# ScalarE issues the transfers of an operand's high part, SyncE those of its low part

**Profile.** How to read it: one execution, slowest core, us unless ns; L and a number is a source line. 1 busy time by engine, 2 the same in 40 slices (tenths; PEclk the granted TensorE clock), 3 DMA queues, 4 the chain that set the end, 5 groups by cost and what they waited for, 6 DMA issues and landing times.

```text
span 990.4 us, 21425 instructions
## 1 busy us (share of the span) xinstructions
PE 853.1 (86%) x5954; PEld 730.6 (74%) x5954; DVE 692.9 (70%) x2500; ACT 587.4 (59%) x2559; POOL 204.7 (21%) x293
## 2 busy tenths in 40 slices
PE   2357689989898989999898989899998989888767
PEld 1246577978787878779697878778797878677665
DVE  2726486877877786968778787868787777856523
ACT  2535456675666757665766667566767657653521
POOL 4001021212131222212121312222121213121202
PEclk9567788989897989988998989899898989788757
DMA  6654726383746545463836565354738364504100
GB/s 202 85 65 64 83 42 82 54 107 56 93 56 85 70 70 67 64 81 53 106 54 86 63 85 71 63 65 66 86 54 106 54 90 59 74 14 50 26 1 11
DMA packets 78995, 68.35 MB, mean 69 GB/s; under 512 B 12904, under 2 KB 78960, under 8 KB 78960
## 3 DMA queue, kind: packets, MB, share of 16 engines
q1 hardware_dynamic: 78960, 67.94, 50.5%
HBM read 13.12 MB, written 4.19 MB: 17 GB/s over the span
## 4 chain that ended last, share of the span: by engine, by line
PE 58%; DVE 13%; issue 8%; DMA 7%; SPq 6%; ACT 4%; POOL 3%; DVEq 1%; POOLq 0%; ACTq 0%
PE attended L1204 9%; PE turned_e L1204 9%; PE attended L1169 8%; PE bank L1071 8%; PE bank L1059 7%; DMA qs<-q_split 6%; PE turned_e L1153 5%; SPq L310 5%; PE scores L1135 4%; ACT space L510 3%; PE attended L1181 3%; PE small L1119 2%; DVE stats L707 2%; DVE h L718 2%; POOL rstd L407 2%
## 5 line engine op out<-in xcount | busy, mean ns | idle before, releaser
L510 ACT ACTIVATE space<-scores,nmax 128x128 f32<-128x128 f32 x1024 | 363.1, 389 | 71.2 <-DVE nmax L774 39.1
L510 ACT ACTIVATION_READ_ACCUMULATOR space<-scores,nmax 128x1 f32 x1024 | 234.4, 229 | 0.0
L774 DVE CUSTOM_DVE_ANT_0 scores<-scores,mask 128x128 f32<-128x128 f32 x512 | 132.7, 324 | 95.6 <-PE scores L1135 95.5
L1169 PEld LDWEIGHTS attended<-v,space 128*128 128x128 f32 x1024 | 129.9, 199 | 2.2 <-issue 0.9
L1169 PE MATMUL attended<-v,space 128*128 128x16 f32 x1024 | 129.6, 259 | 0.5 <-issue 0.5
L1204 PE MATMUL turned_e<-w_experts,turned_h 128*128 128x512 f32 x384 | 115.9, 434 | 2.2 <-DVE space L796 2.2
L1204 PE MATMUL attended<-w_experts,turned_h 128*128 128x512 f32 x384 | 112.2, 415 | 0.0
L724 DVE TENSOR_REDUCE nmax<-scores 128x4 f32<-128x512 f32 x128 | 86.2, 674 | 31.9 <-PE scores L1101 31.8
L450 POOL TENSOR_TENSOR space<-space 128x256 f32<-128x256 f32 x112 | 82.1, 733 | 118.7 <-ACT space L565 109.2
L1101 PE MATMUL scores<-qs,ks 96*128 96x256 f32 x256 | 72.2, 372 | 30.1 <-ACT space L510 16.5
L1204 PEld LDWEIGHTS turned_e<-w_experts,turned_h 128*128 128x128 f32 x384 | 75.3, 210 | 24.5 <-issue 8.1
(11 more groups left out here) (107 smaller groups left out, 1467.9 us busy)
## 6 DMA issues: line engine op xcount, KB each, us to landing
qs<-q_split SPq DMA_DIRECT2D x192, 128.0 KB, 6.4
ks_in<-k_split SPq DMA_DIRECT2D x96, 128.0 KB, 4.9
ks<-k_split SPq DMA_DIRECT2D x96, 128.0 KB, 4.9
x_in<-in_x SPq DMA_DIRECT2D x16, 256.0 KB, 2.7
c_in<-in_ctx SPq DMA_DIRECT2D x16, 256.0 KB, 6.0
out<-space SPq DMA_DIRECT2D x16, 256.0 KB, 4.9
space<-in_L_ffn_expert_weights SPq DMA_DIRECT2D x2, 1024.0 KB, 10.0
w_tok<-w_row SPq DMA_DIRECT2D x64, 4.0 KB
```

The source lines that it names most:

```text
L510: last = nc.scalar.activation(e[:, u % SLOTS, hh, b, :], scores[:, u % 2, col:col + P], ACT.Exp, bias=nmax[:, u, hh * PAIR + b:hh * PAIR + ...
L774: last = nc.vector.tensor_tensor_reduce(block, block, mask[:], 1.0, MASKED, ALU.add, ALU.min, nmax2[:, u, s:s + 1])
L1169: last = nc.tensor.matmul(attended[:, at:at + HD], e2_t[:, u % 2, hh, b, :], v2[:, b, e * HD:(e + 1) * HD], start=True, stop=True)
```

**Starting point.**

| what | value |
|---|---|
| time, median of 3 (lowest to highest) | 989.78 us (986.69 to 991.92) |
| the profiled execution: its time, its span | 992.25 us, 990.4 us |
| TensorE busy (matmuls) | 853.1 us, 86% |
| VectorE busy | 692.9 us, 70% |
| ScalarE busy | 587.4 us, 59% |
| GpSimd busy | 204.7 us, 21% |
| granted TensorE clock, mean | 0.863 |
| transfers of q_split, k_split | 192 + 96 + 96 of 128 KB, all issued by SyncE |
| chain that ended last | PE 58%, DVE 13%, issue 8%, DMA 7%, SPq 6%, ACT 4%, POOL 3% |

**Reference program.**

```python
def attention(xq, xkv, Wq, bq, Wk, bk, Wv, bv):      # 16 heads of 16 channels
    Q, K, V = xq @ Wq + bq, xkv @ Wk + bk, xkv @ Wv + bv
    ...
x = x + self_attention(_layernorm(x)) @ Wo1 + bo1    # softmax over the queries; its sum over the keys weights the query's own row of V
x = x + cross_attention(_layernorm(x), ctx) @ Wo2 + bo2   # masked to |i - j| <= 64
x = x + ffn(_layernorm(x))                           # top 2 of 8 experts, weighted
```

**Change tried.** ScalarE waits for its own rounding and then issues the four transfers that read the high part. SyncE issues the two that read the low part, after VectorE as before. The counts that the readers wait for are the same. The same call of `lay_high` stands behind each of the four roundings.

```diff
--- before.py
+++ after.py
@@ -269,6 +269,11 @@
         def channels(name, c):
             return bank[:, bank_of(name), c * TOK2:(c + 1) * TOK2].rearrange("p (b t) -> p b t", b=PAIR)
 
+        def rows_of(target, b, j):
+            at = b * ROWS + j * HD
+            rows = target[at:at + HD, b] if len(target.shape) == 4 else target[at:at + HD]
+            return rows.bitcast(F32)
+
         def pipeline(eng, iteration):
 
             for i in range(FIRST):
@@ -299,35 +304,32 @@
                              experts[:, c * P:(c + 1) * P, :].rearrange("e p n -> p e n")).then_inc(experts_in, 16)
             sp.wait_ge(zeros_ready, 2)
 
-            def lay_heads(g, n, split, done, target, freed, count=UNITS):
+            def lay_low(g, n, split, done, target, freed, count=UNITS):
 
                 wait_alone(sp, bank_emptied, done)
                 wait_alone(sp, freed, count * g)
-                for j, part in enumerate(SPLIT_PART[n[0]]):
-                    for b in range(PAIR):
-                        at = b * ROWS + j * HD
-                        rows = target[at:at + HD, b] if len(target.shape) == 4 else target[at:at + HD]
-                        sp.dma_start(rows.bitcast(F32), split[:, part, b].bitcast(F32))\
-                            .then_inc(laid[n], 16)
+                j = SPLIT_PART[n[0]].index(1)
+                for b in range(PAIR):
+                    sp.dma_start(rows_of(target, b, j), split[:, 1, b].bitcast(F32)).then_inc(laid[n], 16)
 
             def iteration(i):
                 gp, gs, gc, ge = i - PROJECT, i - SELF, i - CROSS, i - EXPERTS
 
                 def lay_k2():
                     if active(i, CROSS):
-                        lay_heads(gc, "k2", k_split, order(i, "k2") + 1, ks2, cross_scored)
+                        lay_low(gc, "k2", k_split, order(i, "k2") + 1, ks2, cross_scored)
 
                 def lay_q2():
                     if active(i, CROSS):
-                        lay_heads(gc, "q2", q_split, order(i, "q2") + 1, qs2, cross_scored)
+                        lay_low(gc, "q2", q_split, order(i, "q2") + 1, qs2, cross_scored)
 
                 def lay_k1():
                     if active(i, PROJECT):
-                        lay_heads(gp, "k1", k_split, order(i, "k1") + 1, ks1_in, k1_laid, 1)
+                        lay_low(gp, "k1", k_split, order(i, "k1") + 1, ks1_in, k1_laid, 1)
 
                 def lay_q1():
                     if active(i, PROJECT):
-                        lay_heads(gp, "q1", q_split, order(i, "q1") + 1, qs1, self_scored)
+                        lay_low(gp, "q1", q_split, order(i, "q1") + 1, qs1, self_scored)
 
                 def load_context():
 
@@ -502,6 +504,15 @@
                                                 bias=bcol[:, B_AT[name], c:c + 1])
                 last.then_inc(bank_rounded, 1)
 
+            def lay_high(i, g, n, split, target, freed, count=UNITS):
+
+                act.wait_ge(bank_rounded, order(i, n, rounded=True) + 1)
+                wait(act, freed, count * g)
+                for j, part in enumerate(SPLIT_PART[n[0]]):
+                    if part == 0:
+                        for b in range(PAIR):
+                            nc.scalar.dma_start(rows_of(target, b, j), split[:, 0, b].bitcast(F32)).then_inc(laid[n], 16)
+
             def exps(maxed, exped, g, u, nmax, e, total, sign):
                 act.wait_ge(maxed, UNITS * g + u + 1)
                 for hh in range(2):
@@ -597,11 +608,13 @@
                     if active(i, CROSS):
                         wait(act, laid["k1"], MOVES * 16 * (min(i, NG) if isinstance(i, int) else i))
                         high_biased(i, "k2", k_split)
+                        lay_high(i, gc, "k2", k_split, ks2, cross_scored)
 
                 def high_q2():
                     if active(i, CROSS):
                         wait(act, laid["q1"], MOVES * 16 * (min(i, NG) if isinstance(i, int) else i))
                         high_biased(i, "q2", q_split)
+                        lay_high(i, gc, "q2", q_split, qs2, cross_scored)
 
                 def high_h3():
                     if active(i, EXPERTS):
@@ -618,6 +631,7 @@
                         else:
                             wait(act, laid["q1"], MOVES * 16 * gp)
                         high_biased(i, "q1", q_split)
+                        lay_high(i, gp, "q1", q_split, qs1, self_scored)
 
                 def high_k1():
                     if active(i, PROJECT):
@@ -626,6 +640,7 @@
                         else:
                             wait(act, laid["k1"], MOVES * 16 * gp)
                         high_biased(i, "k1", k_split)
+                        lay_high(i, gp, "k1", k_split, ks1_in, k1_laid, 1)
 
                 def high_o1():
                     if active(i, SELF):
```

**Effect.** The edit cost 14.1% of the run time.

The changed kernel takes 1131.36 us at the median (1130.36 to 1132.66, 4 runs) against 990.85 us for the kernel before (4 runs): ratio 1.1413, 95% interval 1.1372 to 1.1454. It is 140.5 us slower, far above the range of 1012 to 1062 us.

What follows compares the result with a forecast made beforehand. The prediction took the chain to run mostly on TensorE, busy 86%, passing through ScalarE's exponentials in each round. Its sum: 990 + 52 (full rounds) + 8 (partly filled) - 8 (earlier landing) - 2 (clock) = 1040 us, range 1012 to 1062.

Steps and rivals of the forecast that it cites:

- the price of one issue: On ScalarE, as on SyncE's queue: 606 ns per issue, so four issues are 2.4 us per operand.
- The issues can't hide behind ScalarE's own arithmetic: At each operand, issues wait for the rounding just ahead and the exponentials stand behind them; 2.4 us per operand exposed.
- k2 and q2 cost 3.2 us a round: Before unit 3's exponentials: 4.8 us of issues less 1.66 us ScalarE idle, about 3.2 us; TensorE's scores wait.
- k1 and q1 cost 0.8 us a round for both: Their issues fall where TensorE has expert matmuls to do; estimated 0.8 us of path for both together.
- A TensorE that waits more has some of its clock back: On TensorE: more waiting returns some of its throttled clock, for which 2 us were taken off.
- What the earlier landing brings: 8 us: At TensorE's 7 waits for q transfers: operands laid up to 2.4 us sooner, likelier 8 us saved.
- 13 full rounds: Over the loop: 4.0 us a round makes 52 us over the 13 full rounds.
- The 8 us for the partly filled rounds: In the partly filled rounds of the loop: some 8 us of added time.

Runs made afterwards that it cites:

- the short and the long version of the unread activations: Kernel before plus unread ScalarE activations per operand, all transfers on SyncE: five of 128x192, 1076.09 us; seven of 128x160, 1120.07 us.

**Why the prediction was wrong.**

The forecast was slower, 1040 us; the kernel took 1131 us. The direction and the price of one issue were right. Wrong were the share of the issues that lies on the path, above all for k1 and q1, and the sign of what the waits do to TensorE's clock.

The main cause of the measured loss is that ScalarE is held by the issues, 2.7 us at each of four places in a round, with TensorE's score matmuls waiting for the exponentials behind them. With unread activations of the same length in place of the issues, and every transfer back on SyncE, eleven full rounds took 713.23 us against 713.24 us for the changed kernel and 601.21 us for the kernel before, and the whole launch 1120 us against 990. With only ScalarE's waits for its own rounding added, the kernel took 988.5 us against 989.5; with the transfers started early, but all issued by SyncE, the ratio was 0.9946.

Point by point:

- An issue takes ScalarE as long as SyncE: taken as 606 ns, four as 2.4 us. Measured 622 ns at the median, and 2.7 to 2.8 us from the rounding to the next exponential, with the gaps. Right.
- The issues can't hide behind ScalarE's own arithmetic. Right: in the timeline nothing of ScalarE's runs in them, and its busy time in eleven rounds hardly moved (394.5 to 397.5 us).
- k2 and q2 cost 3.2 us a round, a delay of 4.8 us less 1.66 us of idle time of ScalarE (which gives 3.1), all of it in front of unit 3's exponentials. With only these two on ScalarE the round grew by 3.4 us. The size holds, but by luck in part: 1.7 us of it is idle time of TensorE, 1.6 us is busy time at a lower clock, which the forecast did not count. And in the changed kernel TensorE already waits 2.05 us for unit 1's exponentials, behind k2's issues alone.
- k1 and q1 cost 0.8 us a round for both, because TensorE has expert matmuls to do there. This is the step that failed. With only these two on ScalarE the round grew by 6.3 us. The expert matmuls are there, but the scores of unit 2 of cross attention stand in the middle of them in TensorE's fixed order. In the round examined they began, before the change, only 0.1 us after the exponentials that free their buffer had ended (546.33 against 546.24 us). That room was in the trace of before, and the forecast did not look at it: it judged by TensorE being busy, not by the next matmul that needs ScalarE. After the change the wait there is 2.73 us, and 0.82 us at the first scores of cross attention, behind k1's issues, which had 1.96 us of room. With k1 and q1 alone TensorE's idle time grew by 39.1 us in eleven rounds, and its busy time, at a lower clock, by 30.8.
- A TensorE that waits more has some of its clock back, minus 2 us. This step failed too, in its sign. In eleven rounds the granted clock went from 0.90 to 0.83 and the same matmuls took 618.7 us instead of 565.7: 53 of the 112 us lost. The loss comes with ScalarE's time and the waits for it, not with the transfers, since the unread activations had it too (0.84, 617.7 us). The stretch behind the 2.73 us wait has a clock of 0.81 where it had 1.00. The Trainium skill, "TensorE: Matmul & The Clock Gate", section "What's actually happening", says that the hardware sets the clock by how busy the engine has been recently; these stretches agree with it.
- What the earlier landing brings: 8 us. Started early by SyncE the transfers alone are worth 0.1 to 1.0%, 1 to 9 us, so the term is at the upper end of that. In the changed kernel's full rounds none of it is to be seen: 713.24 us with the early transfers, 713.23 us with late ones and unread activations. The waits for transfers of q from which the forecast took it were 32.6 us over the launch, but only 2.2 us in the eleven full rounds. One of 13.5 us lay in the filling; in its place the changed kernel's TensorE waited 14.9 us for the copy of k1 that VectorE makes for the same scores, and the kernel with the unread activations, whose transfers all start late, waited 14.7 us for it. The Trainium skill, "DMA: Bandwidth & Descriptors", section "Issuing engines are not separate DMA queues", says that issuing from several engines saves only the sequencer's time of issuing. These rounds agree with it: the second queue brought nothing beyond that time, and the time saved on SyncE was not on the path while the 622 ns each on ScalarE were.
- 13 full rounds. Right: at the measured 10.2 us each they make 132 of the 138 us by which the span grew. With 10.2 us a round in place of 4.0 the forecast's own sum gives 990 + 132 + 8 - 8 - 2 = 1120 us. The 8 us for the partly filled rounds were about 6, what is left of the 138 us.

Left open: 12.8 us of the span between the kernel with the unread activations and the changed kernel, all of it outside the eleven full rounds compared. 4.7 us of it stand in one wait of TensorE for GpSimd in the filling (9.9 us in the changed kernel, 5.2 us in the other); why is not known, and no run was made for it.

**What to carry to other kernels.**

An engine's free share says little of what may be put on it: ScalarE was 59% busy and so had 41% free, yet 2.7 us at each of four places, 10.8 us a round, made the round 10.2 us longer. For every place where work is inserted, find the next instruction of the bounding engine that waits for the engine you load, and read the distance between the two in the timeline; that distance, not the amount of other work nearby, is what covers the insertion. At three of the four places here distance before and wait after add up, in the round examined, to 2.8 us: 0.77 and 2.05, 1.96 and 0.82, 0.09 and 2.73. And where the bounding engine is TensorE, count what new waits do to its clock on the side of the cost: here they nearly doubled it.

**What the runs showed of the hardware.**

- An issue of a transfer within SBUF of 128 KB holds ScalarE for 622 ns at the median, and four in a row for 2.5 us, about the same as SyncE (607 ns).
- Waits of TensorE cost more than their own length. Between the short and the long version of the unread activations TensorE's idle time grew by 1.6 us a round and the round by 3.42 us, and six expert matmuls after a wait of 2.73 us took 2.69 us instead of 1.67 us, at a mean granted clock of 0.58. Over eleven rounds more idle time of TensorE went with a lower clock, from 35.5 us and 0.90 to 94.5 us and 0.83.
- A wait for the engine's own last result, four times a round, cost nothing that can be measured (ratio 0.998, 0.9949 to 1.0011).
